# Attention and expert kernel: a matmul moved behind the scores, normalization moved ahead in the first slots, and matmuls put into TensorE's pauses

### What does this kernel compute?

```python
def gnn(h, adj, W, a):                       # h = layernorm(x)
    Wh = einsum('bnf,fo->bno', h, W)
    e = leaky_relu((Wh @ a1)[:, :, None] + (Wh @ a2)[:, None, :], 0.2)
    e = where((adj > 0) | eye(N), e, -inf)
    return elu(einsum('bij,bjo->bio', softmax(e), Wh))
x = x + gnn(layernorm(x), adj, W, a)
# ffn on rows xt of x: top 2 of 8 experts by softmax(xt @ Wr + br), weights normalized
xe = layernorm(xt) * ln_g[e] + ln_b[e]
y[e] = gelu(xe @ W1[e] + b1[e]) @ W2[e] + b2[e]
x = x + sum_of_top2(weight * y)
```

### Which lines change?

TensorE makes `wh` of a group directly behind that group's scores, one slot later than before; ScalarE takes its copies in the order `xT`, `ex`, `relu`, `wh`. ScalarE normalizes a group ahead of `relu` in the slots with `s < 0` and at its old place in all others. TensorE does 20 matmuls of the identity at its start, 5 matmuls of constants into the bank of `hT` ahead of each wait for `h` (from group 1), and 3 into the bank of the ranks ahead of each wait for the routing; the next real matmuls overwrite these banks.

```diff
 act:
+            def normalize(g, q):
+                ...
             def slot(s, k, j):
                 ...
-                if group(g):
-                    act.wait_ge(s_hp, g + 1)
-                    act.activation(ex[:, q, :, :], hp[:, q, :, :], ACT.Exp).then_inc(s_ex, 1)
                 ...
                     act.copy(xnT[:, q, :, :], ps_xT).then_inc(s_xT, 1)
+                g, q = s, k % 2
+                if group(g):
+                    act.wait_ge(s_hp, g + 1)
+                    act.activation(ex[:, q, :, :], hp[:, q, :, :], ACT.Exp).then_inc(s_ex, 1)
+                if s < 0:
+                    normalize(s + 3, (k + 3) % 2)
+                g, q = s + 2, k % 2
+                if group(g):
+                    act.wait_ge(s_s_ps, g + 1)
+                    ...
+                    act.activation(e_sc[:, q, :, :], ps_s, ACT.Relu, scale=SLOPE - 1.0).then_inc(s_relu, 1)
                 g, q = s + 2, k % 2
                 if group(g):
                     act.wait_ge(s_wh_ps, g + 1)
                     ...
                     act.copy(wh[:, q, :, :], ps_wh).then_inc(s_wh, 1)
-                g, q = s + 2, k % 2
-                if group(g):
-                    act.wait_ge(s_s_ps, g + 1)
-                    ...
-                    act.activation(e_sc[:, q, :, :], ps_s, ACT.Relu, scale=SLOPE - 1.0).then_inc(s_relu, 1)
                 ...
-                g, q = s + 3, (k + 3) % 2
-                if group(g):
-                    act.wait_ge(s_nbias, g + 1)
-                    ...
-                    last.then_inc(s_h, 1)
+                if s >= 0:
+                    normalize(s + 3, (k + 3) % 2)
 pe:
             pe.wait_ge(s_const, 16)
+            for n in range(20):
+                pe.matmul(ps[:, 0, 0:128], ident[:, :], ident[:, :], start=True, stop=True)
             pe.wait_ge(s_w_rows, 16 * 5)
 ...
+            def keep_clock(scrap, n):
+                for _ in range(n):
+                    pe.matmul(scrap.rearrange("p (b d) -> p b d", b=GB), ident_b[:, :],
+                              mask_b[:, :].unsqueeze(1).to_broadcast([128, GB, 128]), start=True, stop=True)
 ...
                     last.then_inc(s_s_ps, 1)
+                g, q = s + 2, k % 2
+                if group(g):
+                    pe.wait_ge(s_hT, g + 1)
+                    if since(g, 1):
+                        pe.wait_ge(s_wh, g)
+                    for b in range(GB):
+                        last = pe.matmul(ps_wh[:, b, :], hT[:, q, b, :], w_gnn[:, :], start=True, stop=True)
+                    last.then_inc(s_wh_ps, 1)
 ...
                 g, q = s + 3, (k + 3) % 2
                 if group(g):
-                    pe.wait_ge(s_h, g + 1)
                     if since(g, 1):
                         pe.wait_ge(s_hT, g)
+                        keep_clock(ps[:, 0, :], 5)
+                    pe.wait_ge(s_h, g + 1)
                     transposes(ps_hT, h, q).then_inc(s_hT_ps, 1)
 ...
                 if routes(s, k):
-                    pe.wait_ge(s_seen, j + 1)
-                    pe.wait_ge(s_both, j + 1)
                     if since(j, 1):
                         pe.wait_ge(s_route, j * ROUTE)
                     else:
                         pe.wait_ge(s_cols, 1)
+                    keep_clock(ps[:, 7, :], 3)
+                    pe.wait_ge(s_seen, j + 1)
+                    pe.wait_ge(s_both, j + 1)
 ...
-                g, q = s + 3, (k + 3) % 2
-                if group(g):
-                    pe.wait_ge(s_hT, g + 1)
-                    ...
-                        last = pe.matmul(ps_wh[:, b, :], hT[:, q, b, :], w_gnn[:, :], start=True, stop=True)
-                    last.then_inc(s_wh_ps, 1)
```

More of the change, by code:

```diff
@@ L490, in _ @@
         def _(act):
+            def normalize(g, q):
+                if group(g):
+                    act.wait_ge(s_nbias, g + 1)
+                    if since(g, 2):
+                        act.wait_ge(s_hT_ps, g - 1)
+                    act.nop(nofuse=True)
+                    for b in range(GB):
+                        last = act.activation(h[:, q, b, :], x1_of(g, b), ACT.Identity, bias=nbias[:, q, b:b + 1],
+                                              scale=rinv[:, q, b:b + 1])
+                    last.then_inc(s_h, 1)
             def slot(s, k, j):
@@ L501, in slot @@
                     act.activation(egap[:, :], gap[:, :], ACT.Exp).then_inc(s_egap, 1)
-                g, q = s, k % 2
-                if group(g):
-                    act.wait_ge(s_hp, g + 1)
-                    act.activation(ex[:, q, :, :], hp[:, q, :, :], ACT.Exp).then_inc(s_ex, 1)
                 g, q = s - 2, k % 2
@@ L511, in slot @@
                     act.copy(xnT[:, q, :, :], ps_xT).then_inc(s_xT, 1)
+                g, q = s, k % 2
[7 more added lines that the diff above has]
+                    act.wait_ge(s_s_ps, g + 1)
+                    if since(g, 2):
+                        act.wait_ge(s_leaky, g - 1)
+                    act.activation(e_sc[:, q, :, :], ps_s, ACT.Relu, scale=SLOPE - 1.0).then_inc(s_relu, 1)
                 g, q = s + 2, k % 2
@@ L517, in slot @@
                     act.copy(wh[:, q, :, :], ps_wh).then_inc(s_wh, 1)
-                g, q = s + 2, k % 2
-                if group(g):
-                    act.wait_ge(s_s_ps, g + 1)
-                    if since(g, 2):
-                        act.wait_ge(s_leaky, g - 1)
-                    act.activation(e_sc[:, q, :, :], ps_s, ACT.Relu, scale=SLOPE - 1.0).then_inc(s_relu, 1)
                 g, q = s + 1, (k + 1) % 2
@@ L1049, in slot @@
                     last.then_inc(s_rank_ps, 1)
-                g, q = s + 3, (k + 3) % 2
-                if group(g):
-                    pe.wait_ge(s_hT, g + 1)
-                    if since(g, 1):
-                        pe.wait_ge(s_wh, g)
-                    for b in range(GB):
-                        last = pe.matmul(ps_wh[:, b, :], hT[:, q, b, :], w_gnn[:, :], start=True, stop=True)
-                    last.then_inc(s_wh_ps, 1)
             phase_a(pe, slot)
```

### Where does the old version spend its time?

One profiled execution on the slowest core, in us unless ns is written; L12 is line 12 of the kernel. 1 busy time (PEld: TensorE's weight loads), 2 busy tenths in 40 slices (PEclk: granted clock), 3 DMA queues, 4 the chain that ended last, 5 costly groups with the idle time before them and its releaser, 6 DMA issues.

```text
span 878.1 us, 23335 instructions
## 1 busy us (share of the span) xinstructions
PE 665.9 (76%) x6594; PEld 569.7 (65%) x6595; DVE 672.7 (77%) x2419; ACT 553.1 (63%) x1043; POOL 553.0 (63%) x552
## 2 busy tenths in 40 slices
PE   3777777877777786582899999999999999991000
PEld 2666666666666665420798999999999999981000
DVE  4799989998998998774577777777777777771890
ACT  2788877777777786431677777777777777770000
POOL 1016777777677777775187777777777777776000
PEclk9998888897897888555899999999999999996555
DMA  6744111111111111113364444444444444431999
GB/s 173 224 120 134 53 54 47 54 54 54 48 51 53 50 51 54 52 54 102 57 100 93 95 97 97 97 93 95 100 97 95 94 95 99 101 80 53 421 406 285
DMA packets 172245, 92.93 MB, mean 106 GB/s; under 512 B 121208, under 2 KB 160781, under 8 KB 170144
## 3 DMA queue, kind: packets, MB, share of 16 engines
q1 hardware_dynamic: 138656, 49.81, 23.6%
q0 software_dynamic: 16896, 34.12, 12.4%
q10 hardware_dynamic: 16640, 8.39, 3.2%
HBM read 30.74 MB, written 44.73 MB: 86 GB/s over the span
## 4 chain that ended last, share of the span: by engine, by line
issue 26%; POOL 24%; PE 16%; ACT 14%; DVE 10%; DMA 5%; POOLq 1%; SPq 0%; ACTq 0%; DVEq 0%
POOL y_d L481 21%; ACT arena L544 5%; ACT arena L555 5%; PE ps L1056 4%; PE ps L994 3%; POOL rows_d L471 3%; PE ps L996 3%; PE ps L973 3%; DMA w2h<-y_d 2%; ACT arena L496 1%; DVE x L947 1%; DVE x L949 1%; PE ps L992 1%; DVE st L645 1%; ACT arena L529 1%
## 5 line engine op out<-in xcount | busy, mean ns | idle before, releaser
L481 POOL DMA_INDIRECT y_d<-w_stage,y_idx x272 | 290.5, 1068 | 105.5 <-issue 105.2
L471 POOL DMA_INDIRECT rows_d<-row_out,idx x256 | 256.5, 1002 | 106.2 <-issue 84.1
L581 ACT ACTIVATE arena<-ps 128x1024 f32<-128x1024 f32 x136 | 138.9, 1021 | 102.9 <-PE ps L1093 101.7
L1106 PE MATMUL ps<-w2h,arena 128*128 x2176 | 196.8, 219 | 3.1 <-DVE arena L921 3.1
L1106 PE MATMUL ps<-w2l,arena 128*128 x1088 | 190.8, 219 | 0.0
L1106 PEld LDWEIGHTS ps<-w2h,arena 128*128 128x128 f16 x2176 | 164.0, 98 | 11.2 <-issue 4.1
L921 DVE TENSOR_TENSOR arena<-arena 128x1024 f16<-128x1024 f32 x136 | 161.1, 1223 | 12.7 <-ACT arena L585 12.7
L1091 PE MATMUL ps<-w_stage,w1h 128*128 128x256 f16 x544 | 149.0, 274 | 20.7 <-DMA w_stage<-rows_d 18.8
L1092 PE MATMUL ps<-w_stage,w1h 128*128 128x256 f16 x544 | 149.0, 274 | 0.0
L1093 PE MATMUL ps<-w_stage,w1l 128*128 128x256 f16 x544 | 148.9, 274 | 0.0
L585 ACT CAST arena<-arena 128x1024 f16<-128x1024 f32 x136 | 142.2, 1046 | 8.0
(11 more groups left out here) (170 smaller groups left out, 1197.0 us busy)
## 6 DMA issues: line engine op xcount, KB each, us to landing
x<-in_x_dram SPq DMA_DIRECT2D x16, 512.0 KB, 3.9
out_dram<-x ACTq DMA_DIRECT2D x16, 512.0 KB, 6.1
y_d<-w_stage,y_idx POOLq DMA_INDIRECT x272
w_stage<-in_L_ffn_W_dram SPq DMA_DIRECT2D x16, 256.0 KB, 6.0
rows_d<-row_out,idx POOLq DMA_INDIRECT x256, 2.3
w1h<-y_d SPq DMA_DIRECT2D x4, 1024.0 KB, 7.5
w1l<-y_d SPq DMA_DIRECT2D x4, 1024.0 KB, 7.6
w2h<-y_d SPq DMA_DIRECT2D x4, 1024.0 KB, 7.8
```

What stands on the lines that cost most here:

```text
L471: pool.indirect_dma_start(rows_d[:, :], bass.IndirectOffsetOnAxis(ap=idx[:, kg, n:n + 1], axis=0), row_out[:, kg, n % GB, :], None).then_i ...
L481: pool.indirect_dma_start(y_d[:, :], bass.IndirectOffsetOnAxis(ap=y_idx[:, k, c:c + 1], axis=0), yw[:, k % YB, c, :], None, bounds_check=P ...
L581: act.activation(hid(q)[:, v, :], ps_up[:, v, :], ACT.Gelu, scale=1.0 / WS).then_inc(s_gelu, 1)
L1106: last = pe.matmul(ps_y(q)[:, n, :], part(q)[:, c, n * 128:(n + 1) * 128], w[:, v], start=c == 0 and m == 0, stop=c == HC - 1 and m == 2)
```

### What were the times without the change?

| what | before |
|---|---|
| median of 3 runs (lowest to highest) | 879.67 us (878.67 to 881.42) |
| the profiled execution: its own time, span of the profile | 879.82 us, 878.1 us |
| busy: PE, DVE, ACT, POOL | 665.9, 672.7, 553.1, 553.0 us |
| granted TensorE clock, mean of the span | 0.857 |
| granted clock in 0 to 100, 100 to 200, 200 to 300, 300 to 400 us | 0.90, 0.86, 0.83, 0.67 |
| DVE busy in 0 to 100, 100 to 200, 200 to 300 us | 77.3, 91.7, 89.7 us |

### What did the forecast say?

The prediction took GpSimd's scatters to bound phase A. From 879.7 us it took 8 us at the first scatter and 4 us of gaps, giving 867.7, say 868 us; range 859 to 876 us with 8 chances in 10.

### Did it help?

The kernel now needs 1.0% less time.

| what | before | after |
|---|---|---|
| median (lowest to highest) | 880.07 us (878.67 to 881.42) | 871.77 us (870.24 to 872.77) |
| ratio after / before, 95% interval | | 0.9896 (0.9874 to 0.9919) |
| span of the profile | 878.1 us | 869.4 us |
| first and last scatter start | 71.0, 410.6 us | 65.4, 402.5 us |
| last scatter start to end of span | 467.5 us | 466.9 us |

Of the 8.7 us by which the span shrank, 8.1 us were there when the last scatter of phase A started. The stretch behind it kept its length to 0.6 us.

A forecast was written before the change was run, and what follows sets the result against it.

The forecast's parts named there:

- the order of PE and ACT is not what bounds the time; GpSimd is: Phase A: GpSimd's 256 scatters, nearly end to end from 71.0 to 410.6 us, set the time.
- a faster steady slot is worth at most 7.6 us: Steady slots of phase A: GpSimd really lacked rows for only about 7.6 us of its 84.1 us of gaps.
- the average of 9.95 us: Phase A: 32 groups' rows came at 9.95 us each, against some 10.6 us each for sending them.
- The backlog of over 30 us: End of phase A: the last rows were ready at 378.2 us, over 30 us before the last scatter began.
- 4 us for smaller gaps between the scatters: Phase A: 4 us counted of the 7.6 us of gaps, as the producers gain on GpSimd.
- 8 us at the first scatter: Fill before the first scatter: new order, faster score matmuls and earlier normalizing start it 8 us earlier.
- Its ceiling of 12 us: Fill before the first scatter: at most about 3 x 4 = 12 us saved over three slots.
- The way to the other side, scrap matmuls in the loop at a low clock: Phase A: eight scrap matmuls per slot pair, groups at 11 us, end near 892 us; chance of slower 0.09.
- Phase B untouched: Stretch after the last scatter: phase B waits for that scatter and does not change.

### Why the prediction hit the time and missed the place of the gain

The kernel became faster, 871.77 us against 880.07 us, because matmuls of constants in TensorE's pauses hold the granted clock of the steady slots at 1.00 and 0.98 instead of 0.86 and 0.83. With the matmuls in the pauses left out and all else of the change kept, the clock was 0.83 and the kernel took 881.71 us against 881.08 us for the kernel before on that chip. With the matmuls of constants alone, in the old order, it took 865.93 us. The new order without any of them was slower than before, at 884.05 us.

The prediction said 868 us, within 859 to 876 us, and the time lies in that range. Its steps, one by one:

- **"the order of PE and ACT is not what bounds the time; GpSimd is", and a faster steady slot is worth at most 7.6 us.** This step failed. The prediction saw the scatters nearly end to end and compared the average of 9.95 us in which a group's rows came with the 10.6 us in which they were sent. The average included the last slots, in which fewer stages are left and the rows come faster; in the steady slots a pair of groups came every 21.32 us, and its sixteen scatters with their pauses needed 20.8 us at their mean length. The backlog of over 30 us, too, arose only in the last two pairs: in the fourteenth of sixteen the scatters began 1.96 us behind their rows. VectorE set the pair: in 200 us it was busy for 181.4 us and waited for 12.0 us, 6.6 us of it for relu behind slow score matmuls. With the matmuls of constants alone these waits shrank to 2.3 us and the pair to 20.39 us. The stretch of the scatters became 9.6 us shorter, more than the 7.6 us allowed: the pauses gave about 5.5 us, and the scatters themselves took 4.1 us less, which the prediction held fixed. Only then does GpSimd no longer stand at a pair's end for want of rows.
- **4 us for smaller gaps between the scatters.** The gaps did not shrink at all (84.1 us before, 84.0 us after). Another saving stood in for a part of this term: the scatters themselves took 254.1 us instead of 256.5 us.
- **The reason for the missing 4 us** lies in a part of the order that the prediction left out: ScalarE now copies xT before it makes ex. That copy holds ex back by about 0.5 us, and VectorE, which sets the pair, waits for ex once per pair (0.49 us in the trace). The Trainium skill, in "PSUM — Partial Sum Buffer", Engine vs sequencer instructions, calls the queues of ScalarE and VectorE strict FIFO. The trace agrees: the input of ex was ready at 137.50 us, the copy went first at 138.68 us, and ex started at 139.15 us. With ex alone put back ahead of the copy, a pair took 20.38 us instead of 21.11 us, the gaps between the scatters fell to 78.3 us, and the ratio to before was 0.9791 (0.9763 to 0.9818) instead of 0.9896 (0.9874 to 0.9919): about 1% of the time was lost by this one swap.
- **8 us at the first scatter.** Measured: 5.6 us, so the mechanism was right and the term too large. Its ceiling of 12 us took the low rate for all three slots, while before the two score matmuls took 1.71 us in the first slot only, 1.12 us in the second and 0.86 us in the third. Order and clock shared it: the order alone started the scatters 3.5 us earlier, the matmuls of constants alone 3.3 us. The first relu came at 15.63 us instead of 19.64 us. Normalizing first gave 1.6 us at the first scatter, and with it put back the time was the same (871.40 us). TensorE still took the attention matmuls and the five matmuls of constants before the transposes of the normalized group. That these five cost part of the missing 2.4 us is not shown: with the matmuls in the pauses left out those transposes came 1.1 us earlier, yet the first scatter came at 66.4 us, 1.0 us later than with them.
- **The way to the other side, scrap matmuls in the loop at a low clock**, did not come: the clock rose. The prediction counted eight of these matmuls in a pair of slots; there are 13, five in each slot and three for the routing.
- **Phase B untouched.** From the last scatter to the end it took 467.5 us before and 466.9 us after.

The time came out near the forecast partly by luck, because two errors met: the steady slots had more to give than was counted, and the swap of ex and xT took most of it back.

### What carries over to other kernels?

Before an engine that is busy from end to end is called the limit, compare its need for one period with the period in the steady part alone; an average over start and drain can hide that another engine sets the pace by a few per cent. In a pipeline of several engines, matmuls of constants in pauses can pay even where TensorE is not the limit, since slow matmuls return as waits of the engine that is: here 9.6 us of 880 between the first and the last scatter. When an engine's program order is changed, look at every operation that moved, and at whether the busiest engine waits for it: a copy of half a microsecond ahead of the wrong operation cost 1%.

### What did the runs show of the hardware beyond this?

The granted clock of the profile says 1.00 for 5 to 15 us before, yet the first four transposes took 1.10 us there and 0.64 us after, behind the 20 matmuls at the start. The durations tell the rate at the start of this kernel; the row of the clock does not.

The mean of the same indirect scatter moved with the kernel around it: 1002 ns before, 992 ns after, 986 ns with the matmuls of constants alone. The traces show where the long ones lie. Before, 41 of the 256 scatters took over 1.05 us; in their first 0.9 us, 32 of these 41 met VectorE's update of `x` (`x<-arena,x`, 128x512, both inputs in SBUF), against 32 of the other 215. With the matmuls of constants alone it was 21 of 25 long ones against 46 of the other 231. VectorE's operation of the same size with an input in PSUM (`arena<-ps,rsm`) met 1 of the 41 and 28 of the 215. That the one lengthens the other was not tried by a run.
